# Segment sums of a state-space mixer: eight narrow matmuls and four exponentials, or one wide matmul and one exponential

**Profiler page.** How to read it: one execution, slowest core, us unless ns; L and a number is a source line. 1 busy time by engine, 2 the same in 40 slices (tenths; PEclk the granted TensorE clock), 3 DMA queues, 4 the chain that set the end, 5 groups by cost and what they waited for, 6 DMA issues and landing times.

```text
span 770.9 us, 14934 instructions
## 1 busy us (share of the span) xinstructions
PE 664.8 (86%) x4295; PEld 594.5 (77%) x4295; DVE 557.5 (72%) x897; ACT 448.7 (58%) x909; POOL 377.9 (49%) x321
## 2 busy tenths in 40 slices
PE   3979989989988869999999987899888988898830
PEld 3668878878877758788888876888888888888830
DVE  5757767767766647775333347999999999999926
ACT  3755764673584343243232236888888888888812
POOL 1023244145225310044447725878777777778724
PEclk9989989999999959999999999999999999999965
DMA  9700000000000028012247005111111101110036
GB/s 320 256 0 1 8 16 8 8 8 14 7 7 14 8 69 375 1 55 82 82 172 231 0 16 219 41 41 34 34 41 41 35 33 41 41 41 33 28 113 234
DMA packets 30677, 54.14 MB, mean 70 GB/s; under 512 B 4525, under 2 KB 26836, under 8 KB 29236
## 3 DMA queue, kind: packets, MB, share of 16 engines
q1 hardware_dynamic: 25924, 40.49, 15.2%
q0 software_dynamic: 4432, 9.33, 3.5%
q10 hardware_dynamic: 288, 3.93, 1.3%
HBM read 35.08 MB, written 18.65 MB: 70 GB/s over the span
## 4 chain that ended last, share of the span: by engine, by line
PE 56%; DVE 16%; issue 12%; ACT 6%; DVEq 4%; DMA 3%; ACTq 1%; SPq 0%; POOL 0%
PE bank L1282 14%; PE bank L1284 12%; PE bank L1283 12%; DVE x2l L1209 5%; PE bank L1403 4%; PE bank L1345 3%; DVEq L1204 3%; DVE rhl L1219 2%; PE bank L1394 2%; PE bank L1378 2%; DMA wres<-experts_dram 1%; DVE res L1275 1%; PE bank L1386 1%; ACT xc L554 1%; PE bank L1341 1%
## 5 line engine op out<-in xcount | busy, mean ns | idle before, releaser
L1209 DVE TENSOR_TENSOR x2l<-wres,x2h 128x768 fp32r<-128x768 f32 x117 | 185.8, 1614 | 12.1 <-ACT x2h L749 11.4
L484 POOL TENSOR_TENSOR x2l<-wres,x2h 128x512 fp32r<-128x512 f32 (+1 forms) x78 | 153.3, 1966 | 70.9 <-ACT x2h L749 69.9
L749 ACT ACTIVATE x2h<-wres 128x768 fp32r (+2 forms) x195 | 155.7, 840 | 2.0 <-issue 1.3
L1282 PE MATMUL bank<-x2h,xsh 128*128 128x256 f32 (+1 forms) x312 | 103.0, 330 | 28.7 <-DVE xsl L1213 28.5
L1284 PE MATMUL bank<-x2h,xsl 128*128 128x256 f32 (+1 forms) x312 | 96.0, 308 | 0.0
L1283 PE MATMUL bank<-x2l,xsh 128*128 128x256 f32 (+1 forms) x312 | 95.7, 307 | 0.0
L1282 PEld LDWEIGHTS bank<-x2h,xsh 128*128 128x128 f32 x312 | 58.6, 188 | 38.2 <-issue 35.4
L472 POOL DMA_INDIRECT slot_x<-xg,slot_i x32 | 34.3, 1072 | 86.0 <-DVE slot_i L1146 47.3
L685 ACT ACTIVATE hh<-gate 128x512 fp32r<-128x512 f32 x40 | 25.3, 632 | 76.1 <-DVE gate L1042 72.4
L577 ACT ACTIVATE seg_e<-bank,sm 128x128 f32<-128x128 f32 x128 | 36.4, 368 | 50.5 <-PE bank L1345 50.4
L1282 PE MATMUL bank<-x2h,wh 128*128 (+1 forms) x160 | 63.8, 399 | 1.9 <-DVE wl L1163 1.7
(11 more groups left out here) (237 smaller groups left out, 1864.2 us busy)
## 6 DMA issues: line engine op xcount, KB each, us to landing
wres<-experts_dram SPq DMA_DIRECT2D x8, 1920.0 KB, 13.1
slot_x<-zero SPq DMA_DIRECT2D x1, 4992.0 KB, 22.9
xg<-slot_x SPq DMA_DIRECT2D x38, 128.0 KB, 2.0
wres<-chosen_y SPq DMA_DIRECT2D x16, 256.0 KB, 5.3
wres<-experts_dram ACTq DMA_DIRECT2D x2, 1920.0 KB, 9.9
xn_d<-xn SPq DMA_DIRECT2D x16, 128.0 KB, 1.7
xg<-xn_d SPq DMA_DIRECT2D x8, 256.0 KB, 2.7
out_dram<-res SPq DMA_DIRECT2D x8, 256.0 KB, 3.6
```

The source lines that it names most:

```text
L484: pool.tensor_tensor(piece(w_low, i), resident(e, i), piece(w_high, i).bitcast(F32), ALU.subtract).then_inc(w_low_ready[i], 1)
L749: act.activation(piece(w_high, i), resident(e, i), ACT.Copy).then_inc(w_high_ready[i], 1)
L1209: dve.tensor_tensor(piece(w_low, i), resident(e, i), piece(w_high, i).bitcast(F32), ALU.subtract).then_inc(w_low_ready[i], 1)
L1282: pe.matmul(out, ah, bh, start=start, stop=False)
```

**Old kernel.**

- Time, median of 3 runs: 769.7 us (768.44 to 771.58)
- The profiled execution, span: 770.9 us
- PE (TensorE) busy, whole span: 664.8 us, 86%
- DVE (VectorE) busy: 557.5 us, 72%
- ACT (ScalarE) busy: 448.7 us, 58%
- POOL (GpSimd) busy: 377.9 us, 49%
- 50 to 95 us (first batch): PE, DVE, ACT busy: 43.92, 32.53, 26.55 of 45 us, granted clock 1.00
- 150 to 205 us (third batch): PE, DVE, ACT busy: 51.19, 38.08, 31.65 of 55 us, granted clock 0.94
- 205 to 260 us (last batches): PE, DVE, ACT busy: 50.11, 36.85, 34.22 of 55 us, granted clock 1.00

**Reference program.**

```python
def _segsum(x):
    cs = jnp.cumsum(x, -1)
    seg = cs[..., :, None] - cs[..., None, :]
    l = x.shape[-1]
    mask = jnp.tril(jnp.ones((l, l), bool))
    return jnp.where(mask, seg, -jnp.inf)
...
dt = jax.nn.softplus(dt_raw + dt_bias)
A = -jnp.exp(A_log)
xd = xc * dtc[..., None]
dA = jnp.transpose(dtc * A, (0, 3, 1, 2))
A_cum = jnp.cumsum(dA, -1)
Lmat = jnp.exp(_segsum(dA))
Y_diag = jnp.einsum('bclhn,bcshn,bhcls,bcshp->bclhp', Cc, Bc, Lmat, xd)
decay_states = jnp.exp(A_cum[..., -1:] - A_cum)
states = jnp.einsum('bclhn,bhcl,bclhp->bchpn', Bc, decay_states, xd)
...
y = (Y_diag + Y_off).reshape(B, L, NHEADS, HEADDIM)
y = y + x * D[None, None, :, None]
y = y.reshape(B, L, D_INNER)
yg = y * jax.nn.silu(z)
...
x = x + _L0_attn_ref(_layernorm(x, axis=-1), ...)
x = x + _L0_ffn_ref(_layernorm(x, axis=-1), ...)
```

**Patch.** The half's eight narrow matmuls become one wide matmul, `seg_row` by `seg_col`, which adds the difference of two cumulative sums for four heads at once, so that one exponential without a bias covers four heads. Its contraction runs over 128 rows: four groups of 32 (4 chunks by 8 heads). To get the rows, one more matmul (`da4` by `upto`) writes the cumulative sums of the batch turned, four times; ScalarE copies them twice (as they are, rounded to fp32r, and with a sign for each group), VectorE combines the copies to high parts, low parts and their negatives, and spreads them over heads (64x1024 elements) and over chunks (64x512). The other halves of `seg_row` and `seg_col` are 0/1 tables that GpSimd and VectorE make once, ahead of the first normalization. At a batch's last chunk TensorE makes the next batch's first half of segment sums after `scan` instead of before `project`, and the second half after `turn_second`; ScalarE squares before the first exponential.

```diff
 
         later = mb("later", [P, P])
         laterr = mb("laterr", [P, P], F32R)
-        uptor = mb("uptor", [P, P], F32R)
         identr = mb("identr", [P, P], F32R)
+        cell = mb("cell", [P, 4 * CH, HEADS])
+        of_group = mb("of_group", [P, 4 * CH])
+        of_head = mb("of_head", [P, HEADS])
+        of_chunk = mb("of_chunk", [P, CH])
+        sign = mb("sign", [P, 2])
+        da4 = mb("da4", [P, 4 * CH * HEADS])
+        cs_high = mb("cs_high", [P, P], F32R)
+        cs_part = mb("cs_part", [P, 2, P])
+        seg_row = mb("seg_row", [P, CH, P], F32R)
+        seg_col = mb("seg_col", [P, HEADS, P], F32R)
         diag_d = mb("diag_d", [P, XT, P])
         conv_s = mb("conv_s", [P, CF * (TAPS + 1)])
         head_s = mb("head_s", [P, 2 * CH * HEADS + XT])
...
         xc = mb("xc", [P, CF, SEQ])
         zs = mb("zs", [P, CH, DI])
         sm = mb("sm", [P, 16, CH * HEADS])
-        dtx, nab, te, u1, rem, ru, cor, lnu, sp, dt, da, ncs, dend, dte, dt_low = (sm[:, i, :] for i in range(15))
+        dtx, nab, te, u1, rem, ru, cor, lnu, sp, dt, dend, dte, dt_low = (sm[:, i, :] for i in range(13))
         cstot = mb("cstot", [P, 2 * CH * HEADS])
         ecstot = mb("ecstot", [P, 2 * CH * HEADS])
-        dah = mb("dah", [P, CH * HEADS], F32R)
-        dal = mb("dal", [P, CH * HEADS], F32R)
         seg_e = mb("seg_e", [P, HEADS, P])
         mt = mb("mt", [P, HEADS, P])
         gb = mb("gb", [P, 2 * P])
...
             pool.affine_select(out=before[:], in_=before[:], compare_op=ALU.is_gt, fill=0.0, base=0,
                                pattern=[[1, NE], [-1, NE]], channel_multiplier=0).then_inc(const_ready, 1)
             pool.memset(xp[:, :, 0:TAPS - 1], 0.0).then_inc(xp_zeroed, 1)
+            pool.memset(cell[:], 0.0).then_inc(cell_ready, 1)
+            pool.wait_ge(cell_ready, 1)
+            pool.affine_select(out=cell[:], in_=cell[:], compare_op=ALU.not_equal, fill=1.0, base=0,
+                               pattern=[[-HEADS, 4 * CH], [-1, HEADS]], channel_multiplier=1).then_inc(cell_ready, 1)
 
             def front_rstd(b):
                 pool.wait_ge(mv1_ready, CH * b + CH)
...
 
             def front_sums(b):
                 act.wait_ge(cs_ps, b + 1)
-                act.wait_ge(cs_step, 2 * b)
+                act.wait_ge(cs_step, b)
                 act.activation(cstot[:], GBB[:, 256:256 + 2 * CH * HEADS], ACT.Copy).then_inc(cs_ready, 1)
+
+            def front_cs_high(b):
+                act.wait_ge(cs_ps, b + 1)
+                act.wait_ge(seg_step, 3 * b)
+                act.activation(cs_high[:], GBB[:, 320:320 + P], ACT.Copy).then_inc(csh_ready, 1)
+                act.activation(cs_part[:, 0, :], GBB[:, 320:320 + P], ACT.Copy, scale=sign[:, 0:1]).then_inc(csh_ready, 1)
 
             def front_exps(b):
                 act.wait_ge(cs_ready, b + 1)
                 act.wait_ge(y1_ready, 3 * b)
                 act.wait_ge(decayed, 2 * b)
                 act.activation(ecstot[:], cstot[:], ACT.Exp).then_inc(ecs_ready, 1)
-                act.wait_ge(cs_step, 2 * b + 2)
+                act.wait_ge(cs_step, b + 1)
                 act.wait_ge(xdd_ready, 3 * b)
                 act.activation(dte, dend, ACT.Exp).then_inc(dte_ready, 1)
 
             def decays(b, c, half):
                 n = b * CH + c
-                for h in range(4 * half, 4 * half + 4):
-                    if h % 4 == 0:
-                        act.wait_ge(seg_ps, 2 * n + half + 1)
-                        act.wait_ge(cs_step, 2 * b + 2)
-                        act.wait_ge(mt_ready, n)
-                    act.activation(seg_e[:, h, :], SEG[:, (h % 4) * P:(h % 4 + 1) * P], ACT.Exp,
-                                   bias=ncs[:, c * HEADS + h:c * HEADS + h + 1]).then_inc(exp_done, 1)
+                act.wait_ge(seg_ps, 2 * n + half + 1)
+                act.wait_ge(mt_ready, n)
+                act.activation(seg_e[:, 4 * half:4 * half + 4, :], SEG[:].rearrange("p (h l) -> p h l", h=4), ACT.Exp).then_inc(exp_done, 1)
 
             def products(b, c):
                 n = b * CH + c
...
                 for c in range(CH if more else CH + 3):
                     one, three_, nxt = behind(b, c, 1), behind(b, c, 3), ahead(b, c, more)
                     if more and c == 3:
+                        front_cs_high(b + 1)
                         front_sums(b + 1)
                         gated_high(*one)
                         front_exps(b + 1)
+                        square(*one)
                         decays(*nxt, 0)
-                        square(*one)
                         if three_:
                             second_turned(*three_)
                         decays(*nxt, 1)
...
             for z in range(CH):
                 front_z(0, z)
             front_silu(0)
+            front_cs_high(0)
             front_sums(0)
             front_exps(0)
             decays(0, 0, 0)
...
             def front_dt(b):
                 dve.wait_ge(ln_ready, b + 1)
                 dve.scalar_tensor_tensor(sp, dtx, 0.0, lnu, ALU.max, ALU.add).then_inc(da_ready, 1)
-                dve.wait_ge(da_ready, 5 * b + 1)
+                dve.wait_ge(da_ready, 3 * b + 1)
                 dve.wait_ge(dt_step, 5 * b + 5)
                 dve.tensor_tensor(dt, sp, cor, ALU.subtract).then_inc(da_ready, 1)
-                dve.wait_ge(da_ready, 5 * b + 2)
+                dve.wait_ge(da_ready, 3 * b + 2)
                 dve.wait_ge(cs_ps, b)
-                dve.scalar_tensor_tensor(da, dt, -1.0, neg_a[:], ALU.mult, ALU.mult).then_inc(da_ready, 1)
-                dve.wait_ge(da_ready, 5 * b + 3)
+                four = lambda ap: ap.rearrange("p (o n) -> p o n", o=1).broadcast_to([P, 4, CH * HEADS])
+                dve.scalar_tensor_tensor(da4[:].rearrange("p (o n) -> p o n", o=4), four(dt), -1.0, four(neg_a[:]), ALU.mult, ALU.mult).then_inc(da_ready, 1)
+
+            def front_segments(b):
+
+                dve.wait_ge(csh_ready, 2 * b + 2)
+                dve.wait_ge(seg_step, 3 * b)
+                dve.scalar_tensor_tensor(cs_part[:, 1, :], cs_high[:].bitcast(F32), sign[:, 1:2], cs_part[:, 0, :], ALU.mult, ALU.add).then_inc(seg_step, 1)
+                dve.wait_ge(seg_step, 3 * b + 1)
                 dve.wait_ge(seg_ps, 2 * CH * b)
-                dve.tensor_copy(dah[:], da).then_inc(da_ready, 1)
-                dve.wait_ge(da_ready, 5 * b + 4)
-                dve.tensor_tensor(dal[:], da, dah[:].bitcast(F32), ALU.subtract).then_inc(da_ready, 1)
+                lows, highs = slice(0, P // 2), slice(P // 2, P)
+                dve.tensor_tensor(seg_col[lows], of_head[lows].rearrange("p (h o) -> p h o", o=1).broadcast_to([P // 2, HEADS, P]),
+                                  cs_part[lows, 1, :].rearrange("p (o l) -> p o l", o=1).broadcast_to([P // 2, HEADS, P]), ALU.mult).then_inc(seg_step, 1)
+                dve.tensor_tensor(seg_row[highs], of_chunk[highs].rearrange("p (c o) -> p c o", o=1).broadcast_to([P // 2, CH, P]),
+                                  cs_part[highs, 1, :].rearrange("p (o l) -> p o l", o=1).broadcast_to([P // 2, CH, P]), ALU.mult).then_inc(seg_step, 1)
 
             def front_sums(b):
                 dve.wait_ge(cs_ready, b + 1)
-                dve.wait_ge(exp_done, CH * HEADS * b)
-                dve.tensor_scalar(ncs, cstot[:, 0:CH * HEADS], -1.0, None, ALU.mult).then_inc(cs_step, 1)
                 dve.wait_ge(dte_ready, b)
                 dve.tensor_tensor(dend, cstot[:, CH * HEADS:], cstot[:, 0:CH * HEADS], ALU.subtract).then_inc(cs_step, 1)
 
...
 
             def scores(b, c):
                 n = b * CH + c
-                dve.wait_ge(exp_done, HEADS * n + HEADS)
+                dve.wait_ge(exp_done, 2 * n + 2)
                 dve.wait_ge(gb_ready, n + 1)
                 dve.tensor_tensor(mt[:], seg_e[:], gb[:, 0:P].rearrange("p (o l) -> p o l", o=1).broadcast_to([P, HEADS, P]),
                                   ALU.mult).then_inc(mt_ready, 1)
...
                     if 0 < c < CH:
                         from_state(b, c)
                     if more and c == 3:
+                        front_segments(b + 1)
                         front_sums(b + 1)
                     if one:
                         gated_low(*one)
...
             front_stats(0)
             dve.wait_ge(const_ready, 5)
             dve.tensor_copy(identr[:], ident[:]).then_inc(diag_ready, 1)
-            dve.tensor_copy(uptor[:], upto[:]).then_inc(diag_ready, 1)
             dve.tensor_copy(laterr[:], later[:]).then_inc(diag_ready, 1)
+            for q, (of_sum, of_high) in enumerate(((0.0, 1.0), (1.0, -1.0), (0.0, -1.0), (-1.0, 1.0))):
+                dve.memset(sign[q * 32:(q + 1) * 32, 0:1], of_sum).then_inc(table_ready, 1)
+                dve.memset(sign[q * 32:(q + 1) * 32, 1:2], of_high).then_inc(table_ready, 1)
+            dve.wait_ge(cell_ready, 2)
+            dve.tensor_reduce(of_head[:], cell[:].rearrange("p g h -> p h g"), AX.X, ALU.add).then_inc(table_ready, 1)
```

(36 more changed lines are left out.)

**Outcome.** The changed kernel takes 750.69 us (749.46 to 751.18, 4 runs) beside 770.23 us for the kernel before in the same comparison.

The account below looks back on a forecast made before the run. The prediction took TensorE to set the pace in the mixer, with ScalarE holding it only at batch hand-overs. 769.7 - 20 (matmuls) + 3 (what comes in) = 752.7 us, forecast as 753 us, between 746 and 761.

Parts of the forecast that it names:

- TensorE sets the pace in the mixer: In the mixer TensorE is busy 43.9 of 45 us (50 to 95 us); ScalarE holds it only at batch hand-overs.
- 20 us for the matmuls: Segment sums: one wide matmul replaces eight, saving 0.55 us per half at full clock, about 1 us at the lower.
- The exponentials counted for nothing: At hand-overs one exponential replaces four, activations come about 1 us earlier, set against segment sums waiting for one another.
- 3 us for what comes in: Cost allowed for VectorE's operands (2.4 us per batch, mostly hidden), the tables and the additional matmul: 3 us in all.
- The tables made before the first normalization: 0/1 tables made once, ahead of the first normalization: claimed to cost about 1 us.
- The additional full-precision matmul: The additional 128-wide matmul in full precision: claimed to cost under 0.5 us per batch.
- Ahead of the first chunk: Before the first chunk, where VectorE's building of operands was expected to show: about 1 us.
- The rival: ScalarE and VectorE set the chunks, operands hold up every hand-over, lower clock spreads: about 774 us; slower given 0.04.

**Why the prediction held, and which of its terms were off.**

**The main cause.** The change made the kernel 19.5 us faster (770.2 to 750.7 us) because each half of segment sums holds TensorE for one wide matmul of 0.23 us where eight narrow ones took 0.84 us, and TensorE is what the middle chunks wait for. With the wide matmul cut into eight pieces of 64 columns, and nothing else undone, the kernel took 773.35 us: all the gain was gone, though some 4 us of this loss came from a longer stretch at the lower clock around the first chunk. Past that stretch the pieces cost 0.56 us for each half, some 18 us for all 32. With four pieces the kernel took 755.74 us. The same 512 columns cost 0.23, 0.40 or 0.81 us for one, four or eight instructions, so what was removed is a cost per matmul of about 0.10 us, not columns. The Trainium skill ("TensorE: Matmul & The Clock Gate", section "LDWEIGHTS (loading the stationary operand)") puts a weight load at its columns divided by 1.2 in ns; an estimate by that page is 107 ns for 128 columns, each narrow matmul here has a load of its own, and the trace's 0.10 us at the full clock agrees; at the lower clock, where eight took 1.60 us, it is 0.20 us each and doesn't. That the load is what sets the 0.10 us wasn't tried by itself. The section "Back-to-back issue gap" of the same page gives about 216 ns for an isolated matmul of 512 columns, near the 0.23 us here, and 131 ns in a sustained stream; here the projections' dense streams of 512 columns run at 0.23 us each too.

**TensorE sets the pace in the mixer: right, outside chunk 0.** From chunk 1 to 2 of a batch the interval fell by 1.28 to 1.38 us; two halves at 0.61 us are 1.22. (From chunk 2 to 3 it fell by 1.51 to 1.55 us, but there the new order also moved half a chunk's segment sums to the hand-over.) From chunk 0 to 1 it fell by 0.3 us on average. There the transposes wait for VectorE's normalization of the next batch, 1.6 to 2.0 us in each batch where it had been 1.0 to 1.1 us. That is 2.4 us more in all, of the 3.7 us that six halves at 0.61 us give.

**20 us for the matmuls: about right, with sizes off that partly cancel.** The forecast took the new matmul at 0.29 us, from a row of the mask matmul whose time in the chain holds a short gap as well; it is 0.23 us, worth 0.06 times 32, some 2 us more. It put some 8 of the 32 halves at the lower clock, where a half saves more; in the profile before, three ran there (at 43.6, 47.4 and 105.4 us). With 29 halves at 0.61 us and three at some 1.2 us (1.60 less 0.43 us) the sum is again 21 us. And it took the 20 us as nearly all on the path, where 2.4 us are taken back between chunks 0 and 1.

**The exponentials counted for nothing: the term that failed.** The forecast saw that one exponential of 0.6 us would replace four of 1.15 us, but set the microsecond so won at each hand-over against the segment sums that now wait for each other, and credited no gain. Put into the kernel before by itself, in a version that leaves out the subtraction of the row's own cumulative sum, the single exponential brought 4.9 us (765.06 us); taken out of the changed kernel, it cost 6.5 us (757.22 us). It acts directly at the hand-overs (0.8 to 1.0 us each, where the clocks are alike) and in the last batch (0.7 to 0.8 us), where the chain passes through ScalarE. The rest goes with the clock: with four exponentials in the changed kernel the granted clock was 0.57 in three stretches of 4 us where it was 1.00 with one; in the second and third batches the intervals between chunks 1 and 3 were the same with four exponentials as with one. At the third batch's hand-over the wait for the activations fell from 2.22 to 1.14 us. By the Trainium skill ("ScalarE: Activation LUTs", section "What ACT_TABLE_LOAD costs") an activation has a fixed part, larger by about 93 ns where a column of biases is an operand, plus 0.833 ns for each element of a row; an estimate by that page is 387 ns for 128 columns with such a bias and 613 ns for 512 without, and the trace agrees with 367 and 597 ns.

**3 us for what comes in: each size was off.** The forecast gave the operands 2.4 us of VectorE per batch, "by half and by a quarter of the elements" of a product of 1.38 us. Those shares give 1.04 us and not 2.4. Measured were 1.22 and 0.69 us for the two spreads and 0.35 us for the combination of 128 columns, 2.26 us in all: the spreads use half the partitions, and that saved little. The tables made before the first normalization, forecast at 1 us, cost nothing: it started 1.0 us later (8.76 instead of 7.75 us), but the first matmul behind the split weights began at 14.73 us, where it had been 14.79. The spreads at the hand-overs, 1.9 us of VectorE each, cost 0.8 us in all, less than the scatter: without them the kernel took 749.88 us. The additional full-precision matmul takes 0.22 us per batch at the full clock. Ahead of the first chunk, where the forecast had 1 us, TensorE waits 5.68 us for the operands in one piece, where the waits of before came to 3.9 us, so 1.8 us more, yet the first scan starts 1.05 us earlier, as what follows is shorter.

**Why so little came in: the order, which the forecast didn't weigh.** The forecast said that VectorE idles about as long at a hand-over as the operands take. That alone doesn't hide them: with the old order of TensorE's and ScalarE's work and the new operands the kernel took 761.63 us, 10.9 us more. TensorE then waited 2.46 us for the operands ahead of the projection and the scan. Moving the segment sums behind the scan fills that time with work which doesn't need them.

**The rival: not what happened, but not empty.** The forecast's way to a slower kernel, 774 us, had VectorE and ScalarE set the chunks, the operands hold up each hand-over, and the lower clock spread. In the changed kernel the operands hold up no hand-over, and up to the last scan the lower clock spreads less, not more: behind the first chunk it takes some 7 us, where it had been some 14 us. VectorE's hold shows only from chunk 0 to 1. With the old order two parts of it come true, the hold-up and the clock (0.52 in the 3 us after the wait); even so it cost 10.9 us and left the kernel faster than before.

**The sum.** The single exponential alone brings 4.9 us; the rest of the change then brings another 14.4 us (765.1 to 750.7 us). The matmuls by their own times would be some 21 us. What lies between can be estimated: the longer wait ahead of the first chunk is 1.8 us, and the longer waits from chunk 0 to 1 are 2.4 us. Another 2.3 us is seen in the scan starts, where the rest of the change brings 16.7 us, but not in the times: behind the mixer, where the change does nothing, the profiles differ by that much. The parts don't add up exactly either: four exponentials in the changed kernel cost 6.5 us, one in the kernel before brought 4.9 us. Part of both, and some 2.5 us of the hand-overs' gain, came with shorter or fewer stretches at the lower clock. The mean clock was 0.956 to 0.959 in all runs of the changed kernel and 0.950 to 0.954 in all but one (0.957) of the kernel before. This share wasn't tried by itself. That the total came within 2.3 us of the forecast is in part luck: the 4.9 us of the exponentials that it didn't count stand against losses of some 6.5 us where it allowed 3.

**What to carry to other kernels.**

Where TensorE sets the pace, count its matmuls before their columns: here four heads in one instruction of 512 columns cost a quarter of eight instructions of 128 columns, and one of the terms (a bias for each row, a sum for each head) can be moved into spare rows of the contraction to get there. New operands from another engine were nearly free here only with other work ahead of them in the consumer's order; compare the time at which they are ready with the time at which the in-order queue reaches them. A shorter instruction on an engine that is mostly idle is worth its difference only at the places where the chain passes through that engine: look for these, a few of them, with what the clock added, gave a quarter of the gain here.

**What the runs showed of the hardware that was not expected.**

The wait's price grew through the clock. With the segment sums left ahead of the projection and the scan, an idle stretch of 2.46 us was followed by 3 us at a granted clock of 0.52. The projection behind it took 2.56 us instead of 1.51 us and the wide matmul 0.59 us up to the next start instead of 0.23 us, so the clock added some 1.4 us to the wait. With the wide matmul cut into eight pieces TensorE waited 5.33 us ahead of the first chunk, about as in the changed kernel (5.68 us), but then stayed at 0.50 from 44 to 64 us while busy nearly all the time, where the changed kernel was back at 1.00 by the window from 48 to 52 us. What kept it low wasn't settled; its clock had been at 0.50 once before, from 35 to 38 us, behind a wait of 1.80 us; and all ten runs of that kernel show a mean clock of 0.943 to 0.951, beside 0.956 to 0.959 for the changed kernel.
